# A decoder layer on one core: experts transposed for pairs of tiles, their down products weighted and summed on VectorE, preparation per batch, and a written-out order of steps

## What was changed

- The experts are computed transposed: the up weights are the stationary operand, the tokens the moving one, so that `hidden` writes the operand of the down product itself; `turn_hidden` and `keep_hidden` are gone. Tiles go in groups (0), (1, 2), (3, 4), (5, 6), (7). The 9 x 192 rows are cut into 14 units of 128 rows (unit 1 has 64; the 64-row rests of two experts share one unit). Two PSUM banks c are left, and two banks y.
- The expert's weight per token can no longer be put into the hidden tile; the down product of each expert is made on its own in y0 or y1, and VectorE adds it, times `comb`, to r3: nine chained additions per tile (`add_shared`, `add_experts`). A round's down product waits until the round before has been added.
- The preparation is done per batch, in 19 fills each of 77-column products (before: 154), with the heads of even and odd number in turn in two banks; the filler products between its fills are gone. Batch 1's is done after batch 0's, before tile 4 needs it.
- q, k and v are one product of 384 columns; xT is loaded once; r3, mv3, out_sb have two or more buffers. wup_rest moves in part to VectorE. The repeated step is replaced by a written-out list of all pieces for each engine.

```diff
-NE = E + 1
-PAIRS = 5
+REST = HALF - P
+UNITS = 2 + 3 * E // 2
+ROUNDS = 1 + E // 2
+PAIR = 2 * P
+PAIRS = TILES // 2
...
+        GROUPS = [(0,), (1, 2), (3, 4), (5, 6), (7,)]
+
+        def group_of(t):
+            return [t in tiles for tiles in GROUPS].index(True)
+
+        def in_group(buffers, t):
+
+            q = group_of(t)
+            n = GROUPS[q].index(t)
+            return buffers[:, q % 2, n * P:(n + 1) * P]
+
+        def added_by(q, r):
+
+            return sum(len(tiles) for tiles in GROUPS[:q]) * (2 * ROUNDS - 1) + len(GROUPS[q]) * (2 * r + 1)
+
...
+                elif pos in HEADED:
+                    scores_side = pos in G_FILLS
+                    needed = {G0: [K0], G1: [K0, K1], G2: [K1], W0: [V0], W1: [V0, V1], W2: [V1]}[pos]
+                    prepared(pe, [n * FILLS + m for m in needed])
+                    even, odd = prep_heads(f), prep_heads(f + 1)
+                    for m, pair in enumerate(zip(even, odd)):
+                        for fill, h in zip(fills, pair):
+                            rows = slice(h % 2 * DH, h % 2 * DH + DH)
+                            w = wq_sb if scores_side else wo_sb
+                            last = mm(prep_bank(fill)[:, m * S:(m + 1) * S], w[rows, h // 2, :],
+                                      kvT[rows, h // 2 + (0 if scores_side else H // 2), n * S:(n + 1) * S])
+                            if m == len(even) - 1:
+                                last.then_inc(prep_mm, 1)
...
-            def tanh(t, e):
-                act.wait_ge(up_done, nth(t, e, NE))
-                act.activation(th[:, e % 3, :], c[e % 3][:, 0:HALF], ACT.Tanh, scale=0.5).then_inc(th_ready, 1)
-
-            def keep_hidden(t, p):
-
-                act.wait_ge(hT_done, nth(t, p, PAIRS))
-                if not is_first(t):
-                    act.wait_ge(down_done, nth(t - 1, p, PAIRS))
-                w = 3 * P if p < PAIRS - 1 else 2 * P
-                act.copy(hT[:, p, 0:w], c[2 * p % 3][:, 0:w]).then_inc(hT_ready, 1)
-
...
+            def tanh(q, k):
+
+                rows = REST if k == 1 else P
+                act.wait_ge(up_done, nth(q, k, UNITS))
+                w = len(GROUPS[q]) * P
+                act.activation(th[0:rows, k % 2, 0:w], c[k % 2][0:rows, 0:w], ACT.Tanh, scale=0.5).then_inc(th_ready, 1)
+
...
-            def up(t, e):
-
-                if is_first(t):
-                    pe.wait_ge(wup_low_ready, e + 1)
-                    if e < 3:
-                        bank_prepared(e)
-                if e == 0:
-                    pe.wait_ge(x2_low_ready, nth(t))
-                    if not is_first(t):
-                        pe.wait_ge(hT_ready, nth(t - 1, 3, PAIRS))
-                elif e == 1:
-                    if not is_first(t):
-                        pe.wait_ge(h_ready, nth(t - 1, NE - 2, NE))
-                elif e == 2:
-                    wait_before(pe, hT_ready, t, PAIRS)
-                elif e % 2:
-                    pe.wait_ge(hT_ready, nth(t, (e - 3) // 2, PAIRS))
+            def up(q, k):
+
+                if q == 0:
+                    low_ready(pe, k // 2)
+                    if k < 2:
+                        bank_prepared(k)
+                if k == 0:
+                    pe.wait_ge(x2_low_ready, GROUPS[q][-1] + 1)
+                if q > 0 or k > 1:
+                    pe.wait_ge(h_ready, nth(q, k - 2, UNITS))
+                m = REST if k == 1 else P
+                width = len(GROUPS[q]) * P
+                xh, xl = x2T_high[:, q % 2, 0:width], x2T_low[:, q % 2, 0:width]
+                for half in range(2):
+                    ps = c[k % 2][0:m, half * PAIR:half * PAIR + width]
+                    high, low = [w[:, k, half * P:half * P + m] for w in (wup_high, wup_low)]
+                    mm(ps, high, xh, stop=False)
+                    mm(ps, low, xh, start=False, stop=False)
+                    last = mm(ps, high, xl, start=False)
+                last.then_inc(up_done, 1)
+
+            def down(q, r):
+
+                if q == 0:
+                    if r == 0:
+                        pe.wait_ge(ld["wdown"], 16)
+                        pe.wait_ge(fills_made, 1)
+                        bank_prepared(2)
+                    if r == 1:
+                        bank_prepared(3)
+                pe.wait_ge(h_ready, nth(q, units_of(r)[-1], UNITS))
+                if q > 0 or r > 0:
+                    pe.wait_ge(added, added_by(q, r - 1) if r else added_by(q - 1, ROUNDS - 1))
+                if r == 0:
+                    for t in range(len(GROUPS[q])):
+                        for k in units_of(r):
+                            last = mm(y[0][:, t * D:(t + 1) * D], hT[:, k, t * P:(t + 1) * P], wdown_sb[:, k, :],
+                                      start=(k == 0), stop=(k == 1))
                 else:
-                    pe.wait_ge(h_ready, nth(t, e - 3, NE))
-                ps = c[e % 3][:, 0:2 * HALF]
-                mm(ps, x2T_high[:, :], wup_high[:, e, :], stop=False)
-                mm(ps, x2T_high[:, :], wup_low[:, e, :], start=False, stop=False)
-                mm(ps, x2T_low[:, :], wup_high[:, e, :], start=False).then_inc(up_done, 1)
-
-            def turn_hidden(t, p):
-                pe.wait_ge(h_ready, nth(t, min(2 * p + 1, NE - 1), NE))
-                for j, w in enumerate((P, P, P) if p < PAIRS - 1 else (P, HALF - P)):
-                    last = pe.transpose(c[2 * p % 3][0:w, j * P:(j + 1) * P], hid[:, p, j * P:j * P + w], ident[:, :])
-                last.then_inc(hT_done, 1)
-
-            def down(t, p):
-
-                if is_first(t):
-                    pe.wait_ge(ld["wdown"], 16)
-                if p == 0:
-                    if is_first(t):
-                        bank_prepared(3)
-                    wait_before(pe, r3_ready, t)
-                pe.wait_ge(hT_ready, nth(t, p, PAIRS))
-                for j, w in enumerate((P, P, P) if p < PAIRS - 1 else (P, HALF - P)):
-                    last = mm(y[:, 0:D], hT[0:w, p, j * P:(j + 1) * P], wdown_sb[0:w, 3 * p + j, :],
-                              start=(p == 0 and j == 0), stop=(p == PAIRS - 1 and j == 1))
+                    first, middle, second = units_of(r)
+                    for t in range(len(GROUPS[q])):
+                        for ps, k in zip(y, (first, second)):
+                            pe.matmul(ps[:, t * D:(t + 1) * D], hT[:, k, t * P:(t + 1) * P], wdown_sb[:, k, :],
+                                      start=(t == 0), stop=False, skip_group_check=True)
+                    for t in range(len(GROUPS[q])):
+                        for n, ps in enumerate(y):
+                            rows = slice(n * REST, (n + 1) * REST)
+                            last = pe.matmul(ps[:, t * D:(t + 1) * D], hT[rows, middle, t * P:(t + 1) * P],
+                                             wdown_sb[rows, middle, :], start=False, stop=True, skip_group_check=True)
                 last.then_inc(down_done, 1)
 
...
+            qkv(0); turn_q(0); turn_context(); prepare(0, 0); prepare(0, 1); prefix(0, 0); prepare(0, 2); prefix(0, 1)
+            prepare(0, 4); prepare(0, 5); earlier_tiles(0); prepare(0, 6); turn_o(0); proj(0); prepare(0, 8); qkv(1)
+            prepare(0, 10); prepare(0, 12); turn_z(0); turn_q(1); prepare(0, 14); prepare(0, 16); prepare(0, 17)
+            scores(0, 0); earlier_tiles(1); prefix(1, 0); prepare(0, 18); scores(0, 1); prefix(1, 1); prepare(1, 0)
+            prepare(1, 1); prepare(1, 2); scores(0, 2); prepare(1, 4); turn_o(1); turn_probs(0, 0); proj(1)
+            prepare(1, 5); qkv(2); prepare(1, 6); turn_probs(0, 1); prepare(1, 8); turn_z(1); turn_probs(0, 2)
...
-            def gate_g(t, e):
-
-                dve.wait_ge(th_ready, nth(t, e, NE))
-                dve.scalar_tensor_tensor(act_g[:, e % 3, :], th[:, e % 3, :], 1.0, c[e % 3][:, 0:HALF],
+                dve.tensor_scalar(comb[:, t % 4, :], chosen[:, :], rcsum[:, 0:1], 0.5, ALU.mult, ALU.mult).then_inc(comb_ready, 1)
+
+
+            def gate(q, k):
+
+                rows = REST if k == 1 else P
+                dve.wait_ge(th_ready, nth(q, k, UNITS))
+                w = len(GROUPS[q]) * P
+                dve.scalar_tensor_tensor(act_g[0:rows, k % 2, 0:w], th[0:rows, k % 2, 0:w], 1.0, c[k % 2][0:rows, 0:w],
                                          ALU.add, ALU.mult).then_inc(gated_ready, 1)
 
-            def hidden(t, e):
-
-                if e == 0:
-                    dve.wait_ge(comb_ready, nth(t))
-                dve.wait_ge(gated_ready, nth(t, e, NE))
-                dve.scalar_tensor_tensor(hid[:, e // 2, e % 2 * HALF:(e % 2 + 1) * HALF], act_g[:, e % 3, :],
-                                         comb[:, e:e + 1] if e < E else 0.5, c[e % 3][:, HALF:2 * HALF],
-                                         ALU.mult, ALU.mult).then_inc(h_ready, 1)
+            def hidden(q, k):
+
+                rows = REST if k == 1 else P
+                if q > 0 and k in (0, 2, 5, 8, 11):
```

(97 more changed lines are left out.)

675 lines of the change are left out of this document (292 added, 383 removed).

## What the kernel has to compute

```python
logits = xf @ gate_w.T                       # 8 experts, top 2
topk_w = softmax(topk_logits)
comb = zeros((N, E)).at[arange(N)[:, None], topk_idx].add(topk_w)
for e in range(8):
    g = xf @ w_up[e, :192].T                 # 128 -> 192
    u = xf @ w_up[e, 192:].T
    y = silu(g) * u @ w_down[e].T            # 192 -> 128
    out = out + comb[:, e:e + 1] * y
shared = silu(xf @ sg_gate.T) * (xf @ sg_up.T) @ sg_down.T
return shared + out
```

## The kernel as it stood

| | us |
|---|---|
| median of 3 runs | 203.74 (197.83 to 206.76) |
| profiled execution | 197.11 |
| its span in the trace | 195.4 |
| TensorE products (PE) busy | 180.4 (92%) |
| VectorE (DVE) busy | 141.2 (72%) |
| ScalarE (ACT) busy | 125.3 (64%) |
| GpSimd (POOL) busy | 114.1 (58%) |

### One profiled run, no edit

One profiled execution on the slowest core, in us unless ns is written; L12 is line 12 of the kernel. 1 busy time (PEld: TensorE's weight loads), 2 busy tenths in 40 slices (PEclk: granted clock), 3 DMA queues, 4 the chain that ended last, 5 costly groups with the idle time before them and its releaser, 6 DMA issues.

```text
span 195.4 us, 3863 instructions
## 1 busy us (share of the span) xinstructions
PE 180.4 (92%) x1188; PEld 159.6 (82%) x1188; DVE 141.2 (72%) x482; ACT 125.3 (64%) x500; POOL 114.1 (58%) x203
## 2 busy tenths in 40 slices
PE   6899989886989999999999999999999999999691
PEld 6797778774869889989899899889898888987580
DVE  2865763965896798599679977986898586575642
ACT  2238336966875897589559947975897479354240
POOL 3629868588859657774786588558657424130101
PEclk9999999999799999999999999999999999999999
DMA  4996000000000000000000000000000000000000
GB/s 116 337 412 265 3 15 0 2 18 1 0 0 17 0 2 0 18 0 0 3 27 0 2 18 27 0 0 5 13 2 3 15 0 0 3 13 0 0 13 13
DMA packets 3787, 6.67 MB, mean 34 GB/s; under 512 B 555, under 2 KB 2552, under 8 KB 3768
## 3 DMA queue, kind: packets, MB, share of 16 engines
q1 hardware_dynamic: 3624, 6.42, 9.5%
q10 hardware_dynamic: 144, 0.02, 0.1%
HBM read 5.91 MB, written 0.52 MB: 33 GB/s over the span
## 4 chain that ended last, share of the span: by engine, by line
PE 79%; DVE 8%; ACT 4%; DMA 4%; issue 2%; POOL 1%; SPq 1%; POOLq 0%; DVEq 0%
PE c L688 23%; PE b L688 18%; PE y L688 14%; PE c L884 6%; PE aS L688 5%; PE b L829 5%; PE aM L688 5%; DMA wv_sb<-in_wv 4%; ACT probs L584 2%; PE b L848 1%; DVE hid L1172 1%; DVE o_in L1076 1%; SPq L310 1%; ACT hT L621 1%; ACT th L613 1%
## 5 line engine op out<-in xcount | busy, mean ns | idle before, releaser
L584 ACT ACTIVATE probs<-b,top 128x77 f32<-128x77 f32 x128 | 40.2, 350 | 0.8 <-DVE top L1114 0.8
L445 POOL TENSOR_TENSOR probs<-probs,rden 128x462 f32<-128x462 f32 (+1 forms) x24 | 21.0, 875 | 24.1 <-DVE rden L1120 24.1
L688 PE MATMUL y<-wdown_sb,hT 128*128 128x128 f32 x224 | 32.9, 278 | 0.0
L621 ACT COPY hT<-c 128x384 f32<-128x384 f32 (+1 forms) x40 | 18.7, 467 | 21.1 <-PE c L884 21.1
L688 PEld LDWEIGHTS y<-wdown_sb,hT 128*128 128x128 f32 x224 | 29.8, 191 | 1.5
L584 ACT ACTIVATION_READ_ACCUMULATOR probs<-b,top 128x1 f32 x128 | 29.5, 232 | 0.0
L688 PE MATMUL c<-wup_high,x2T_high 128*128 128x384 f32 x72 | 28.2, 392 | 1.2 <-ACT hT L621 1.0
L613 ACT ACTIVATE th<-c 128x192 f32<-128x192 f32 x72 | 25.2, 352 | 6.4 <-PE c L688 5.7
L1164 DVE SCALAR_TENSOR_TENSOR act_g<-th,c 128x192 f32<-128x192 f32 x72 | 23.4, 341 | 6.5 <-ACT th L613 6.4
L688 PE MATMUL c<-wup_low,x2T_high 128*128 128x384 f32 x72 | 24.5, 340 | 0.0
L688 PE MATMUL c<-wup_high,x2T_low 128*128 128x384 f32 x72 | 24.4, 339 | 0.0
(11 more groups left out here) (171 smaller groups left out, 406.1 us busy)
## 6 DMA issues: line engine op xcount, KB each, us to landing
wup_sb<-in_wup SPq DMA_DIRECT2D x3, 576.0 KB, 10.0
wdown_sb<-in_wdown SPq DMA_DIRECT2D x1, 896.0 KB, 12.6
q_sb<-in_q SPq DMA_DIRECT2D x1, 581.0 KB, 6.1
wo_sb<-in_wo SPq DMA_DIRECT2D x1, 512.0 KB, 7.6
x_sb<-in_x SPq DMA_DIRECT2D x1, 512.0 KB, 8.4
out<-out_sb SPq DMA_DIRECT2D x8, 64.0 KB, 1.6
xTt<-in_xT SPq DMA_DIRECT2D x7, 64.0 KB, 2.5
k_sb<-in_k SPq DMA_DIRECT2D x1, 384.8 KB, 4.9
```

The costliest lines, as they stand in the source:

```text
L445: pool.tensor_tensor(w, w, rden[:, h0:h1].unsqueeze(2).to_broadcast([P, h1 - h0, S]), ALU.mult).then_inc(p_ready, 1)
L584: last = act.activation(probs[:, h * S:(h + 1) * S], (b0, b1, b0)[g][:, (h - h0) * S:(h - h0 + 1) * S], ACT.Exp, bias=top[:, h:h + 1], acc ...
L621: act.copy(hT[:, p, 0:w], c[2 * p % 3][:, 0:w]).then_inc(hT_ready, 1)
L688: return pe.matmul(ps, lhsT, rhs, start=start, stop=stop)
```

## Expected

The prediction took TensorE to set the time, VectorE not far off. TensorE +1, VectorE's additions +4 and about 8 us of idle time won back gave net -4: profiled 193 us, median about 200, range 189 to 210.

## On the chip

The kernel now needs 6.9% more time.

| | before | changed |
|---|---|---|
| median | 200.79 us (197.10 to 206.76, 4 runs) | 211.0 us (210.07 to 211.6, 4 runs) |
| ratio, 95% interval | 1 | 1.069 (1.063 to 1.076) |
| profiled execution, its span | 197.11, 195.4 us | 211.6, 209.9 us |
| TensorE products busy | 180.4 us | 189.7 us |
| VectorE busy | 141.2 us | 171.9 us |

The changed kernel is about 7% slower. (The times of the kernel before scatter because its own TensorE clock falls in some executions; the ratio leaves those out.)

A forecast was written before the change was run, and what follows sets the result against it.

The forecast's parts named there:

- VectorE's additions +4 us: VectorE, nine chained additions per tile: about 165 us busy instead of 141, each waiting for the one before; +4 us.
- 8 us of idle time won back: TensorE's idle gaps, some 15 us in all: order per tile, batch 1's preparation and an earlier start win back about 8.
- the removed filler products: TensorE: the twelve fillers go, counted as -2.6 us.
- the earlier start of tile 0: Batch 0's first tile starts earlier; part of the about 8 us of idle time to be won back, not sized alone.
- a lone product at 0.07 to 0.11: TensorE, the two lone tiles: 84 up products of 128 columns each, estimated at 0.07 to 0.11 us per product.
- its +6 us: TensorE, stated as "all in all" after the up products of pairs and lone tiles were priced: +6 us.
- its sum of +1: TensorE over the whole run: transposes -12.3, down products +7.1, +6, preparation +3, fillers -2.6; it gets no shorter.
- the forecast's strongest way to the other side: VectorE becomes the bound, additions hold both output banks, down products and TensorE wait: 209 us; slower in general had 0.25.
- the forecast 24 us: VectorE's busy time: 141 us into about 165, from additions of +24.5 less 2.3 for the one they replace.
- ScalarE's saving: ScalarE loses the 18.7 us of hidden copies, which hid behind TensorE.
- The preparation by batch: TensorE: preparation per batch doubles its products at half the width, +3 us.

## Review

### Why the prediction was wrong

The prediction was 200 us with a range of 189 to 210, from a profiled execution of 193 us against 197.1: TensorE's work unchanged, VectorE's additions +4 us, and 8 us of idle time won back by the written order and the preparation per batch. Measured were 211.0 us, and a span 14.5 us longer than before.

**The main cause is the TensorE clock in the head, and behind it idle time that came where the forecast wanted to win some.** Of the 14.5 us, 6.4 are in the head (until VectorE scales tile 0's x2, the input of its experts). Behind it the run is 8.1 us longer: TensorE is busy 142.5 us there instead of 139.9, 2.6 us more, and idle 14.7 us instead of 9.2, 5.5 us more. With the cut at tile 7's first up product, that is 4.7 us more before it, where TensorE's idle time grew by 5.4 us, and 3.4 us more after it, where its work grew by 3.3 us.

**The head runs at half the TensorE clock.** This was the first step that failed: the forecast counted the removed filler products as 2.6 us won, and the earlier start of tile 0 as idle time won back. It had no term for the clock. TensorE waited from 9.1 to 10.65 us, the granted clock fell to 0.50 (1.2 GHz) and stayed there until about 37 us. With 34 filler products put into the waits and nothing else changed, the clock was 0.998 over the run, tile 0's x2 came at 46.35 instead of 52.74 us (before the change 46.33), and the span was 203.7 instead of 209.9 us. That is shown, and these 6.2 us are 43% of the loss. What opened the wait is read from the timelines, and no run put the old order back: with q, k and v of tile 0 placed first, the context is turned at 8.79 us instead of 6.44, and TensorE waits 1.56 us for it instead of 0.57. The twelve removed fillers stood later (the first at 12.88 us), so they can't have opened it. Whether they would have brought the clock back sooner was not tried.

**The lone last tile is dearer.** From tile 7's first up product on, TensorE is busy 16.4 us in 23.0, before the change 13.1 in 19.7; about 0.5 us of the difference are what was left of pair (5, 6), the rest is tile 7's own. Cut at tile 7's x2, the end looks 6.9 us longer, but over half of TensorE's 6.3 us of work more there belongs to pair (5, 6), about 7.0 us instead of 3.4 for tile 6. By the forecast's own terms a lone tile costs TensorE 0.6 to 3.9 us more than before. The distance from one up product to the next, from TensorE's timeline (kernel before, 384 columns; changed, 256 columns; changed, 128 columns and then the 64-wide unit):

```profile
119.28 0.34 PE L688 MATMUL c<-wup_low,x2T_high 128*128 128x384 f32 x1
119.45 0.34 PE L688 MATMUL c<-wup_high,x2T_low 128*128 128x384 f32 x1
```

```profile
183.96 0.28 PE L680 MATMUL c<-x2T_high,wup_high 128*128 128x256 f32 x1
184.08 0.28 PE L680 MATMUL c<-x2T_high,wup_low 128*128 128x256 f32 x1
...
187.37 0.27 PE L680 MATMUL c<-x2T_high,wup_low 128*128 128x128 f32 x1
187.49 0.27 PE L680 MATMUL c<-x2T_low,wup_high 128*128 128x128 f32 x1
187.60 0.22 PE L680 MATMUL c<-x2T_high,wup_high 128*64 128x128 f32 x1
187.66 0.22 PE L680 MATMUL c<-x2T_high,wup_low 128*64 128x128 f32 x1
```

That is 0.173, 0.118, 0.111 and 0.06 us: half the tokens cost nearly as much as all of them. Half the stationary width costs half at 128 columns; at 256 the 64-wide unit's products are 0.117 us apart, no closer than the full ones. A lone tile's up products take 78 x 0.111 + 6 x 0.06 = 9.0 us against 27 x 0.173 = 4.7 before, its down products, 36 records instead of 28, about 4.0 us at 0.111 against 3.1 for the downs and 1.5 for the transposes before. The forecast had put a lone product at 0.07 to 0.11; the upper bound was right. But its +6 us fits its sum of +1 only if it stands for the up products alone, and for these its terms allow 4.5 to 11.1; the distances give 3 x 9.9 + 2 x 9.0 - 37.4 = +10. This term was sized 4 us too small. In the end the alternation of two banks adds waits on `hidden`, and each round of additions stands between two down products. With fewer additions (20 instead of 64) the end was 1.0 us shorter. With one of three up products left out for the lone tiles, a stretch of 10.0 us in the end became 9.2 for 1.8 us of products fewer; then TensorE's clock fell to 0.50, and the whole run took 213.2 us. So the work more is read from the busy times, and how much of the end's length it makes is not shown: the one run that took products away got less than half of them back as time.

**VectorE's load, the forecast's strongest way to the other side, is not what happened.** Its busy time rose by more than the forecast 24 us, to 171.9 us, and it has 31% of the chain. Yet with 44 of the experts' 64 additions gone (and filler products in the head, as in the run compared with) VectorE was busy 161.1 instead of 172.2 us, and the stretch from tile 2 to tile 7 took 92.5 instead of 92.9 us. The +4 us for it in the sum was 1 at most, in the end. A share of 19 in 20 us on an engine, and many pieces of the chain, don't make it the bound: as the additions went, VectorE's share of the chain fell from 29% to 21%, TensorE's rose from 54% to 67%, and the stretch was as long as before.

**The middle gained idle time instead of losing it.** This was the second step that failed: 8 us of idle time were to be won by the written order. Between the two scalings of x2, of tile 0 and tile 7, TensorE is busy 120.4 us instead of 124.1, but the stretch is 127.9 instead of 126.6 us: the old order kept it busy 98%, the new one 94%. Most of the 3.7 us less are no saving, but the work of pair (5, 6) that now stands behind tile 7's x2. With that work counted to the middle, TensorE is as busy as before (126.1 and 126.8 us) and idle 8.1 us instead of 2.7. The kernel before even has a short fall of its own clock in this stretch (0.55, 0.50, 0.50 and 0.75 in the four us from 48 to 52), so at the full clock it would be a little further ahead. Less work on TensorE doesn't help there: with 28 up products fewer for tile 0 it was busy 1.9 us less and the middle 0.3 us shorter. The longest waits of TensorE in the middle are for the scaled x2, 2.9 us in all (1.6 before), and about 1.3 us of the middle are GpSimd holding VectorE up in that scaling: with GpSimd's kv_low held back until x2 was scaled, the scaling took 0.35 instead of 1.28 us and the middle 126.8 instead of 128.1. The other waits are spread over many pieces of VectorE and ScalarE, and their cause stays open, as no kernel here has another order of the middle.

**What was right.** The forecast said that TensorE would get no shorter, that ScalarE's saving would bring nothing (it was 12.8 us less busy, and the kernel no faster), and that any gain had to come from idle time. Its way to the other side gave 209 us, near the 211.0 measured; that is luck, as VectorE's additions, which it names as the cause, didn't set the middle and cost about 1 us in the end. The preparation by batch was put at +3 us and has both signs in it: a product of K or V with 77 columns takes 0.21 us, so two are dearer than the one of 154 columns before (0.31), but the products by heads run two at a time on different halves of the rows, 0.21 us for both where one of 154 columns took 0.33.

### What to carry to other kernels

When the first pieces are reordered, look at the granted clock over TensorE's first waits: the clock lost after a wait of 1.56 us cost 6 us here, spread over 27 us of slower products, and fillers in the waits gave them back. When weights become the stationary operand, price each product from a measured distance, and a group that is half full at nearly the price of a full one (0.111 against 0.118 us a product); whether such a group costs less where another engine has to be waited for was not tried. A milestone cuts two executions at the same piece, not at the same work: before a stretch is called longer or busier, check what stands on each side of the cut. And work saved on the binding engine in an ordered schedule is time only if what fed it comes earlier too: compare the busy share of the same stretch, not only the busy time.

### What the runs showed of the hardware

- An fp32r product with 128 stationary columns came no closer to the next than 0.111 us at 128 moving columns; at 256 it was 0.118, at 384 0.173. With 64 stationary columns it was 0.06 at 128 moving columns and 0.117 at 256.
- VectorE's scaling of 128 columns, in and out of SBUF, took 1.28 us when a GpSimd instruction of 1.27 us had started 0.06 us earlier, and 0.35 us without one. The Trainium skill states such a rule in "SBUF — State Buffer", section "Who interferes with whom", for VectorE's 2-port modes, which by that section `tensor_scalar` can enter: "Whoever issues first gets the shared pair for the whole instruction; the other fully blocks". The two lengths agree with it: the scaling ended 0.07 us after the GpSimd instruction.
- An addition out of PSUM took 342 ns for 128 columns and 218 ns for 8: narrowing an operation is a poor way to take its cost away, leaving it out is better.
- The clock can be lost to less work: 28 products fewer for each lone tile took the granted clock of the end from 0.98 to 0.79, and the run from 211.0 to 213.2 us; the clock over the whole run was 0.90 in all four executions, against 0.93 to 0.94.
- The same wait need not cost the clock: of two kernels with the same 34 fillers and the same pieces in the head, one lost the clock at 19.9 us after a wait of 0.70 us at about 17 us, and the other kept 1.00 after the same wait of 0.72 us.
- The products of two row halves overlap. From TensorE's timeline of the changed kernel, two products into two banks that start together:

```profile
41.33 0.27 PE L680 MATMUL c<-kvT,q_sb 64*128 64x77 f32 x1
41.33 0.27 PE L680 MATMUL y<-kvT,q_sb 64*128 64x77 f32 x1
```
